# The first layer's order of work: one tile's maxima, exponentials and V product in one step, and the second chunk projected ahead of the first scores

**Profiler page.** How to read it: one execution, slowest core, us unless ns; L and a number is a source line. 1 busy time by engine, 2 the same in 40 slices (tenths; PEclk the granted TensorE clock), 3 DMA queues, 4 the chain that set the end, 5 groups by cost and what they waited for, 6 DMA issues and landing times.

```text
span 381.6 us, 6146 instructions; the slowest of 8 cores (372.7 to 381.6 us)
## 1 busy us (share of the span) xinstructions
PE 295.3 (77%) x2228; PEld 221.9 (58%) x2228; DVE 241.2 (63%) x506; ACT 170.5 (45%) x322; POOL 118.4 (31%) x207
## 2 busy tenths in 40 slices
PE   1264790876398548999997999989898989898994
PEld 0253780866297448877876888955565344434353
DVE  3453480588298728395468789848896887878023
ACT  3141261374239325144452456432333657575760
POOL 4043253005441644446345764424352000000000
PEclk9996697789679868899999999999999999999998
DMA  7545899858886998803427343795102910000001
GB/s 129 124 93 108 145 79 155 183 103 141 185 142 148 125 215 168 114 5 102 93 50 193 116 111 103 173 245 136 25 0 50 188 32 0 2 3 0 2 2 57
DMA packets 100577, 38.57 MB, mean 101 GB/s; under 512 B 78229, under 2 KB 96282, under 8 KB 100162
## 3 DMA queue, kind: packets, MB, share of 16 engines
q1 hardware_dynamic: 98018, 33.94, 46.0%
q10 hardware_dynamic: 2304, 4.20, 4.6%
q0 software_dynamic: 224, 0.03, 0.2%
HBM read 28.79 MB, written 9.22 MB: 100 GB/s over the span
## 4 chain that ended last, share of the span: by engine, by line
PE 42%; DVE 20%; DMA 14%; ACT 9%; issue 8%; SPq 3%; POOL 2%; ACTq 0%; POOLq 0%
PE PS L1101 23%; DMA scr_qk<-piece 5%; DVE nmp L893 4%; DMA piece<-scr_qk 4%; ACT piece L1081 3%; PE PS L1300 3%; DMA xs<-in_x 3%; PE PS L1263 3%; PE PS L1159 3%; PE PS L1287 3%; DVE piece L833 2%; DVE piece L724 2%; PE PS L1178 2%; DMA piece<-scr_c 2%; SPq L524 2%
## 5 line engine op out<-in xcount | busy, mean ns | idle before, releaser
L1101 PE MATMUL PS<-xb,piece 128*128 128x512 f32 (+1 forms) x336 | 80.5, 386 | 11.1 <-DVE xb L724 8.6
L1101 PEld LDWEIGHTS PS<-xb,piece 128*128 128x128 f32 x336 | 58.3, 203 | 21.6 <-DVE xb L724 9.0
L893 DVE TENSOR_REDUCE nmp<-PS 128x1 f32<-128x512 f32 (+1 forms) x96 | 53.4, 596 | 17.9 <-PE PS L1266 16.6
L1081 ACT ACTIVATE piece<-PS 128x1024 f32<-128x1024 f32 (+3 forms) x64 | 41.9, 705 | 19.5 <-PE PS L1290 11.7
L1101 PE MATMUL PS<-piece,piece 128*128 128x512 f32 (+1 forms) x216 | 47.9, 369 | 0.0
L823 DVE TENSOR_REDUCE nm<-PS 128x4 f32<-128x512 f32 x32 | 20.0, 684 | 34.3 <-PE PS L1159 34.3
L1159 PE MATMUL PS<-piece,piece 104*128 104x128 bf16 x128 | 16.8, 297 | 30.7 <-DMA piece<-scr_qk 19.1
L711 POOL TENSOR_TENSOR piece<-piece,piece 128x512 fp32r<-128x512 f32 x20 | 30.2, 1511 | 31.1 <-ACT piece L1047 31.1
L1101 PEld LDWEIGHTS PS<-piece,piece 128*128 128x128 f32 x216 | 36.9, 209 | 4.7
L1263 PE MATMUL PS<-piece,piece 103*128 103x512 bf16 (+1 forms) x96 | 31.6, 350 | 4.6 <-DVE nmp L893 1.7
L1159 PEld LDWEIGHTS PS<-piece,piece 104*128 104x128 bf16 x128 | 14.1, 122 | 32.4 <-issue 24.6
(11 more groups left out here) (150 smaller groups left out, 543.1 us busy)
## 6 DMA issues: line engine op xcount, KB each, us to landing
scr_qk<-piece SPq DMA_DIRECT2D x8, 384.0 KB, 7.9
piece<-scr_qk SPq DMA_DIRECT2D x16, 192.0 KB, 4.0
piece<-in_w_gate SPq DMA_DIRECT2D x10, 256.0 KB, 4.7
piece<-in_w_up SPq DMA_DIRECT2D x10, 256.0 KB, 4.6
piece<-in_w_down SPq DMA_DIRECT2D x10, 256.0 KB, 5.4
piece<-scr_qk SPq DMA_DIRECT2D x16, 128.0 KB, 3.7
scr_c<-piece ACTq DMA_DIRECT2D x8, 256.0 KB, 2.7
piece<-scr_c SPq DMA_DIRECT2D x8, 256.0 KB, 3.8
```

The costliest lines, as they stand in the source:

```text
L893: V.tensor_reduce(nmp[:, hh, i, part:part + 1], PS[:, BANK[event], 0:a_width(i, part)], AX.X, ALU.max).then_inc(s["a_maxed"], 1)
L1081: A.activation(PT[n % 2][:, 2 * p:2 * p + 2, 0:w], PS[:, 2 * p:2 * p + 2, 0:w], ACT.Exp, scale=SCALE).then_inc(s["p_ready"], 1)
L1101: last = M.matmul(to, left(a, k), right(z, k), start=start and n == 0, stop=stop and n + 1 == len(passes))
```

**Timings so far.**

| | before |
|---|---|
| time, median of 3 | 382.24 us |
| the profiled execution: its own time | 383.31 us |
| its span on the slowest core | 381.6 us |
| TensorE busy | 295.3 us (77%) |
| VectorE busy | 241.2 us (63%) |
| ScalarE busy | 170.5 us (45%) |
| GpSimd busy | 118.4 us (31%) |
| chain that ended last | TensorE 42%, VectorE 20%, DMA 14%, ScalarE 9%, issue 8% |

**Reference program.**

```python
# x: (4, 1024, 256); 16 heads of 16
xn = layernorm(x)
q, k, v = split(xn @ W_qkv + b_qkv)
attn = softmax(q k^T / 4)          # over the 16 heads of one token: einsum 'bshd,bsgd->bshg'
ctx  = attn @ v
gate = sigmoid((xn @ Wq^T) @ routers^T)       # 255 gates of a tree of depth 8
leaf = product of gate or 1 - gate along each of 256 paths
x = x + ctx @ W_out + b_out + (leaf @ leaf_values) @ Wout_w^T + Wout_b
xn = layernorm(x)                  # second layer
x = x + causal_attention(xn)       # 16 heads over 1024 tokens
      + experts(xn)                # 2 shared halves and 8 experts, top 2 by the router
```

**Patch.** Step i now holds the maxima, the exponentials and the V product of tile i, and the context's normalisation and output of tile i-1; there is one step less. `qk0` of a later chunk is made one side at a time in two successive steps, and a later tile's `stack0` comes in the step before its maxima, at that step's head. The second chunk (tiles 2 and 3) is normalised, projected and split ahead of the first stacks, with parts tiles of its own (the new pair in the experts' area), so its copies don't wait for the first chunk's stores. The folding of weights (`fold`, before a part of `weights0`) stands behind it and takes four banks of the ring. The logits and the experts are cut in at `low1` of tile 3, which now stands in step 5.

The diff, without the renaming of semaphores:

```diff
@@ -135,37 +135,36 @@
         if 0 <= j < TB:
             order.extend([(kind, 0, Q4 * j + b) for b in range(Q4)] if quads else [(kind, 0, j)])
 
-
-    chunk = i // CH + (2 if i % CH else 1)
-    odd, even = ((i % CH == p) * (chunk < NCH) for p in (1, 0))
-    tiles, sides = range(CH * chunk, CH * (chunk + 1)), (2 * chunk, 2 * chunk + 1)
+    even = i % CH == 0
+    enter = [n for n in range(i + 2 * CH, i + 3 * CH) if even and n < TB]
+    side = [CH * ((i + 3) // CH) + even] * (0 < i and (i + 3) // CH < NCH)
+    if i + 1 >= 2 * CH or i == 0:
+        for n in (CH, CH + 1) if i == 0 else (i + 1,):
+            of("stack0", n)
     of("max0", i, True)
-    of("norm1", i - 3)
     of("neg0", i)
-    of("exp0", i - 1, True)
-    order += [("norm0", 0, j) for j in tiles] * odd
-    of("ctx0", i - 2)
-    of("leafT0", i - 1)
-    of("llow0", i - 1)
-    order += [("qk0", 0, u) for u in sides] * even
-    of("clow0", i - 2)
-    if i + 1 >= TB - CH:
-        of("stack0", i + 1)
+    of("leafT0", i)
+    order += [("qk0", 0, u) for u in side]
+    of("norm1", i - 2)
+    of("negT0", i)
+    of("llow0", i)
+    of("ctx0", i - 1)
     of("vg0", i + 1)
-    of("turn1", i - 3)
-    order += [("turn0", 0, j) for j in tiles] * odd
-    of("pv0", i - 1)
-    of("cload0", i - 1)
-    order += [("split0", 0, u) for u in sides] * even + [("low0", 0, j) for j in tiles] * odd
-    of("low1", i - 3)
-    of("out0", i - 2)
-    of("add0", i - 2)
-    of("negT0", i)
-    of("stats1", i - 2)
     of("tree0", i + 1)
+    of("turn1", i - 2)
+    of("low1", i - 2)
+    of("exp0", i, True)
+    of("clow0", i - 1)
     of("vload0", i + 1)
-    if CH <= i + CH < TB - CH:
-        of("stack0", i + CH)
+    order += [("split0", 0, u) for u in side]
+    of("out0", i - 1)
+    order += [("norm0", 0, n) for n in enter]
+    of("pv0", i)
+    of("cload0", i)
+    order += [("turn0", 0, n) for n in enter]
+    of("add0", i - 1)
+    of("stats1", i - 1)
+    order += [("low0", 0, n) for n in enter]
     return order
 
 
@@ -240,19 +239,20 @@
     first = range(CH)
     enter = lambda tiles: [(e, 0, j) for e in ("norm0", "turn0") for j in tiles]
     low = lambda tiles: [("low0", 0, j) for j in tiles]
-    alone = enter(first) + [("weights0", 0, 0)] + low(first) + [("weights0", 0, 1)]
-    alone += [("qk0", 0, 0), ("qk0", 0, 1), ("split0", 0, 0), ("split0", 0, 1), ("weights0", 0, 2)] + [("stack0", 0, j) for j in first]
-    alone += [("vg0", 0, 0), ("tree0", 0, 0), ("vload0", 0, 0), ("stats0", 0, 1)] + enter(range(CH, 2 * CH)) + low(range(CH, 2 * CH))
-    for i in range(OWN + 2):
-        alone += slot(i) + ([("wload0", 0, 0)], [], [("wload", 0, 0)], [("wload", 0, 1)], [], [])[i]
-        if i >= WW:
-            n = i - WW
+    second = range(CH, 2 * CH)
+    alone = enter(first) + [("weights0", 0, 0)] + low(first) + [("qk0", 0, 0), ("qk0", 0, 1), ("split0", 0, 0), ("split0", 0, 1)]
+    alone += enter(second) + low(second) + [("weights0", 0, 1), ("qk0", 0, 2), ("qk0", 0, 3)] + [("stack0", 0, j) for j in first]
+    alone += [("split0", 0, 2), ("split0", 0, 3), ("fold", 0, 0), ("vg0", 0, 0), ("tree0", 0, 0), ("vload0", 0, 0), ("stats0", 0, 1)]
+    for i in range(OWN + 1):
+        alone += slot(i) + ([("wload0", 0, 0)], [("wload", 0, 0)], [("wload", 0, 1)], [], [])[i]
+        if i >= WW - 1:
+            n = i - WW + 1
             alone += [("wload", 0, n + 1)] * (n > 0) + [("WH", 0, n), ("WL", 0, n)]
-    alone.insert(alone.index(("exp0", 0, Q4)), ("weights0", 0, 3))
-
-    rest = [e for i in range(OWN + 2, TB + 3) for event in slot(i)
-            for e in [event] + [None] * (3 if i > TB and event[0] in ("ctx0", "clow0", "add0", "norm1", "turn1") else 0)]
-    cut = rest.index(("low1", 0, OWN - 1)) + 7
+    alone.insert(alone.index(("clow0", 0, 0)), ("weights0", 0, 3))
+
+    rest = [e for i in range(OWN + 1, TB + 2) for event in slot(i)
+            for e in [event] + [None] * (3 if i >= TB and event[0] in ("ctx0", "clow0", "add0", "norm1", "turn1") else 0)]
+    cut = rest.index(("low1", 0, OWN - 1)) + 1
     alone += rest[:cut] + [("logits", 0, 0)]
     beside = rest[cut:]
 
@@ -283,10 +284,12 @@
         turn = 0
         for event in part:
             if event[0] in LAST_READ:
-                bank[event] = ring[turn % len(ring)]
-                turn += 1
-                before[event] = [last[bank[event]]] if bank[event] in last else []
-                last[bank[event]] = event
+                taken = [ring[(turn + k) % len(ring)] for k in range(FOLDS if event[0] == "fold" else 1)]
+                turn += len(taken)
+                bank[event] = taken[0]
+                before[event] = [last[n] for n in taken if n in last]
+                last.update((n, event) for n in taken)
+                assert taken == list(range(taken[0], taken[0] + len(taken)))
             elif event in KEPT:
                 before[event] = [last[n] for n in KEPT[event] if n in last]
     return bank, before
@@ -363,7 +366,7 @@
         rq_r, wout_r, lw_r = (take([2, KD, D], F32R) for _ in range(3))
         KS0, QS0 = [take([CH, Q4, H, UT], BF16)], [take([CH, Q4, H, UT], BF16)]
         XF0 = [take([CH, Q4, KD, UT]) for _ in range(2)]
-        parts0 = [take([CH, Q4, 3, KD, UT], BF16) for _ in range(2)]
+        parts0 = [[take([CH, Q4, 3, KD, UT], BF16) for _ in range(2)]]
         V0 = [take([GT, 32]) for _ in range(2)]
         nrT = [take([P], BF16) for _ in range(2)]
         Vt = [take([H, DK]) for _ in range(2)]
@@ -409,6 +412,9 @@
         braw = take([5 * D], rows=1)
         blow = take([4 * D], F32R, rows=1)
 
+        free[0] = experts_at
+        parts0.append([take([CH, Q4, 3, KD, UT], BF16) for _ in range(2)])
+
         free[0] = hidden_at
         KS0.append(take([CH, Q4, H, UT], BF16))
         QS0.append(take([CH, Q4, H, UT], BF16))
@@ -552,14 +558,14 @@
                     ch, side = divmod(n, 2)
                     sp.wait_ge(s["split_ready"], n + 1)
                     sp.dma_start(scr_qk0[ch, side].rearrange("j c a d h b t -> (d h) (j c a) (b t)"),
-                                 parts0[side].rearrange("p j c a b t -> p (j c a) (b t)")).then_inc(s[("partsq_stored", "partsk_stored")[side]], 16)
+                                 parts0[ch == 1][side].rearrange("p j c a b t -> p (j c a) (b t)")).then_inc(s[("partsq_stored", "partsk_stored")[side]], 16)
                 elif kind == "stack0":
                     ch, j = divmod(n, CH)
                     buf = buffer0(n)
                     sp.wait_ge(s["partsq_stored"], 16 * (ch + 1))
                     sp.wait_ge(s["partsk_stored"], 16 * (ch + 1))
                     if ch == 1:
-                        sp.wait_ge(s["low_done"], 2)
+                        sp.wait_ge(s["folds_read"], 1)
                     elif ch > 1:
                         sp.wait_ge(s["e0_scored"], Q4 * (LAST_IN_PLACE[n] + 1))
                     for dst, side in ((KS0[buf], 1), (QS0[buf], 0)):
@@ -643,11 +649,11 @@
             G.tensor_scalar(ones_r[:, :], ident[:, :], 0.0, 1.0, ALU.mult, ALU.add).then_inc(s["consts_ready"], 1)
             G.memset(bias_r[:, :].bitcast(F32), 0.0).then_inc(s["zeros_ready"], 1)
             power(0, CH, 1)
+            power(CH, CH, 2)
             pool.wait_ge(s["blow_ready"], 1)
             G.dma_start(bias_r[1:2, :], blow.bitcast(F32)).then_inc(s["bias_ready"], 16)
             for i in range(2):
                 G.memset(V0[i][:, :, DK:32], 1.0).then_inc(s["ones_ready"], 1)
-            power(CH, CH, 2)
             step.did(G.memset(mask_q[:, :], 0.0))
             step.did(G.memset(mask_k[:, :], 0.0))
 
@@ -938,8 +945,10 @@
                 elif kind == "qk0":
                     ch, side = divmod(n, 2)
                     act.wait_ge(s["qk_done"], n + 1)
-                    if ch >= 1:
+                    if ch >= 2:
                         act.wait_ge(s[("partsq_stored", "partsk_stored")[side]], 16 * ch)
+                    elif ch == 1:
+                        act.wait_ge(s["split_ready"], n - 1)
                     got = PS[:, BANK[event], :].rearrange("p (b j t) -> p b j t", b=KD, j=CH)
                     if n == 0:
                         act.wait_ge(s["bcols_loaded"], 16)
@@ -1013,6 +1023,9 @@
                     A.copy(clT[n % 2][:, 0, KD:2 * KD, :], in_blocks(PS[:, BANK[event], 0:D])).then_inc(s["lhigh_ready"], 1)
                 elif kind == "WH":
                     act.wait_ge(raw_loaded[n % 2], 48 * (n // 2 + 1))
+                    if n == 0:
+                        act.wait_ge(s["partsq_stored"], 2 * 16)
+                        act.wait_ge(s["partsk_stored"], 2 * 16)
                     if n == WW - 1:
                         act.wait_ge(s["bias_ready"], 16)
                     elif n >= WW:
@@ -1110,10 +1123,10 @@
                 event = (kind, g, n)
                 for sem, count in bank_reads(event):
                     pe.wait_ge(sem, count)
-                if kind == "weights0" and n == 2:
-
```

(33 more changed lines are left out.)

**Outcome.** The edit cost 9.2% of the run time.

The changed kernel takes 417.81 us, the median of 4 runs (414.50 to 419.26), against 381.86 us before on the same chip: 1.092 times as long, 95% interval [1.088, 1.097]. That is 36 us slower where 16 us faster was forecast. The profiled execution took 419.26 us, with a span of 417.5 us. In some executions one die of the chip runs at a lower granted clock and the time is some per cent longer; the ratios here leave these executions out on both sides.

A forecast was written before the change was run, and what follows sets the result against it. Between 30 and 157 us, DRAM round trips and engine order were taken as the bound, not TensorE's arithmetic. Experts 26 us earlier less 10 us of moved work gave 16 us gained: 366 us, between 354 and 378.

The forecast's parts named there:

- About 16 us a tile: Early tiles' closed loop through DRAM: named parts 8.9 us plus an estimated 7, hardly better than 16.0 before.
- The experts' stage starts near 127 us, 26 us earlier: Start of the experts: 41 + 5 x 16 + 6, near 127 us instead of 153.4, as one step fewer is needed.
- a delay of 1 to 2 us: First scores: may come 1 to 2 us later, since chunk 1's store meets chunk 0's loads.
- About 10 us of work moved beside the experts: Behind the experts' start, TensorE almost full: one tile's work, about 10 us, moves there and is subtracted from the gain.
- the waits for stacked keys and queries: TensorE ahead of later chunks' scores: the 11.6 us wait goes nearly whole, the later waits (19.1 us in three stretches) shrink.
- the other side: Early tiles and experts: loop of 20 us a tile, moved work stalls experts, about 387 us; slower by over 1%: 0.08.

**Why the prediction was wrong.**

**The main cause.** The reordered steps make a tile's way serial. Before, the exponentials of a step belonged to the tile whose maxima had been found a step ago, and the output to the tile before that; every wait had a step's other work in front of it. After, maxima, negation, turn, exponentials and V product of one tile follow one another in every engine's order, and the context of the tile before must be back from DRAM ahead of the exponentials. The price stands in two places. The first is the first two steps: from the scores of tile 0 to those of tile 2 it takes 50.7 us, where it took 27.3, and TensorE is idle for 25.9 us of them, not for 11.7; the longest wait, 14.8 us, is that of the first output projection, which now stands ahead of tile 1's V product, for the converted weights. From tile 2 to tile 5 the pace is nearly that of before, 51.7 us against 49.6, and the step that is saved gives most of the delay back, so that the logits begin 7.5 us late. The second is the stretch between the logits and the second layer's first key projection, 97 us instead of 68: the earlier start of the experts leaves more of the first layer beside them and puts more of the experts ahead of the keys (60 of their 100 events, not 53), and TensorE works there at a mean granted clock of 0.90, not 0.97. Of the 36 us that are lost, 29 appear here, in part because a tile less is done when the logits begin. With only the experts' start put a step later, as much is done by then as before the change (825 matmuls and 821): there the logits begin 13.4 us later than before the change and the keys 22.4 us later.

That the new schedule of the steps is responsible is shown: with the second chunk projected early and the steps as before, the kernel took 383.17 us, 1.003 times the kernel before, and with the reordered steps 417.81 us, 1.092 times. How it divides is shown in part. With the experts alone started a step later the ratio was 1.062 (two executions, no interval). With the output and the experts a step later it was 1.064, with the V load also behind the context load in the queue 1.056, with the weights' conversion also ahead of the first normalisation 1.037. So of the first of these three steps back the later start of the experts can be all, the queue's share is small and not certain (the intervals overlap), and the conversion's 7 us are measured side by side (403.4 and 396.4 us).

**What wasn't parted.** The last 3.4 points, between the kernel with all three moves and the one with the early chunk alone, go with the maxima and exponentials in one step, with the rest of the step's new order, and with the point at which the experts are cut in, directly behind the second layer's input of tile 3 in the former, six events later in the latter. TensorE's waits for the negated maxima, 18.1 us in eight places, would point to the exponentials; but the kernel with the three moves reaches the logits at 154.0 us, where the kernel before reached them at 153.4, and loses its time behind them, 80.9 us to the first key projection instead of 68.0. Which of the three it is stays open: a run that puts only the exponentials back, or only the point of the cut, was not made, and moving the turn alone changed nothing (1.092 again).

**"About 16 us a tile."** This is the step that failed first: a loop of 8.9 us of named parts and 7 for the rest, the same for all five steps from the first scores to the experts. The loop was seen and its named parts were sized well: store 2.2, load 3.8 and exponentials 2.4 us on the page after. But the estimate of 7 us for the rest put side by side what stands in line. Missing were the first output projection, which TensorE's order has ahead of the V product and which waits for the context and the remaining weights (14.8 us once); V's own store to DRAM, 7 to 8 us of the chain for tiles 0 and 1, since a next tile's V no longer has a step's time; VectorE's negation in the line; and the queue, in which a context's request waits behind a V's. The five steps took 102.3 us, not 80. They weren't slow alike: the first two took 21.0 and 29.7 us, the next three 17.2 each. So the estimate of the pace came near once the steps ran; what it had no term for is the start, where the context's return, the remaining weights' conversion and V's first stores stand in line. (Loading these weights earlier changed nothing, 1.097; converting them earlier brought 7 us in the kernel with the longer way of the output.)

**"The experts' stage starts near 127 us, 26 us earlier."** It started 7.5 us later, at 160.8. The sum was first scores at 41, five steps of 16, and 6 us behind them. The first scores stood at 39.8 (a delay of 1 to 2 us had been feared, they came 1.2 us sooner), the five steps took 22.3 us more than reckoned, and the 6 us were 18.7, with a wait of 8.5 us for the second layer's input of tile 3; before the change the same stretch, from the last tile's scores to the logits, had taken 11.4. And the start was the wrong thing to reckon with. With the V load behind the context load the logits began 7.1 us sooner and the profiled execution was 4 us shorter; with the experts a step later they began 6 us later and it was 11 us shorter. What the end follows is the first key projection: the time behind it stays at 160 to 165 us in all the kernels traced here, though a varying part of the experts is left for it.

**"About 10 us of work moved beside the experts."** The stretch that took it became 28.8 us longer, the larger part of the loss, not 10. The term was too small, and sized as work, not as stalls. From the logits to the keys 549 matmuls ran, not 415, in 97 us, not 68. TensorE was busy 88.1 us against 64.7, idle 8.9 against 3.3. Work put ahead of the keys is gained behind them only if TensorE sets the time there, and 33 matmuls fewer left 159 us where there had been 160; what does set the time there wasn't looked into.

**The clock.** The forecast had no term for it. The same matmuls kept TensorE busy for 20.5 us longer. Taken over stretches of 2 us, busy time times granted clock adds up to 276 us before and 283 us after; so I estimate that the clock is some 14 of the 20.5, about as much as the 15.4 us of added idle time, and the other 6 stay open. A wait of 8.5 us ends in front of the logits; this is the stretch around it (columns as in the windows above, the granted clock third from the end).

```profile
156.00:160.00 4.00, 0.00 (x0) 0.00 (x0) 2.18 (x2) 1.49 (x6) 0.00 (x0) 0.55 0.69 118
160.00:164.00 4.00, 3.16 (x15) 3.19 (x16) 0.42 (x1) 0.24 (x1) 3.01 (x14) 0.50 0.34 41
164.00:168.00 4.00, 4.00 (x27) 4.00 (x28) 0.00 (x0) 0.83 (x3) 1.03 (x3) 0.50 0.35 33
168.00:172.00 4.00, 4.00 (x19) 3.04 (x19) 0.69 (x1) 1.75 (x3) 0.00 (x0) 0.75 0.00 0
```

0.50 is the lower level, 1.2 GHz. TensorE, idle before, is busy from 160.8 on and is still granted half its clock until about 170; the logits take 5.25 us where they took 2.82. In the stretches that follow the granted clock is lower again behind waits of 3.1 us (from 219), 3.9 (from 281) and 2.1 (from 304), whereas before the change the clock stands at 1.00 in every 4 us from 164 to 370 us. The Trainium skill, "TensorE: Matmul & The Clock Gate", part 1, has the array throttled by default and released by activity; the trace agrees.

**What was right.** That the waits for stacked keys and queries would go: they went, from 19.1 and 11.6 us to 0.8. They were not the bound: the early projection alone, with the steps as before, shortened the wait in front of tile 2 from 11.6 to 8.1 us and brought the logits forward by 5.1 us, at an unchanged 383 us. And the way in which the time would end on the other side was named: a loop of 20 us a tile, with the moved work stalling the experts. It was priced at 387 us, without the clock and with too little work moved; and that five steps came to 20.5 us in the mean is luck in part, since no loop of 20 us ran evenly: two slow first steps made the mean.

**What to carry to other kernels.**

A software pipeline's lag is not latency to be saved. Before a stage is drawn into the step of the one that feeds it, write down every engine's and every queue's order of one step, and add up what then stands in line between two returns of the same tile, trips through DRAM and one-time work included; if the sum is above the present step, the change can lose, however many DMA waits it removes. Do the sum for the first steps by themselves, where one-time loads and conversions stand in line and no other tile's work covers them. Look in the trace for the point that the end follows (here the first key projection, not the start of the experts), and where TensorE waits, read the granted clock behind the wait as well: here it cost about as much as the waits did.

**What the runs showed of the hardware.**

The first instruction of VectorE's negation, on 128x16 values, usually takes 0.18 us. In three of the changed kernel's steps it took 2.0, 3.4 and 2.6, as GpSimd was subtracting an expert's weights. Timeline, kernel after:

```profile
111.02 3.44 POOL L701 TENSOR_TENSOR piece<-piece,piece 128x1536 fp32r<-128x1536 f32 x1 [2.86 <-ACT piece L1033]
...
112.51 1.99 DVE L753 TENSOR_SCALAR ns<-nm 128x16 bf16<-128x16 f32 x1
...
127.47 3.43 POOL L701 TENSOR_TENSOR piece<-piece,piece 128x1536 fp32r<-128x1536 f32 x1 [0.88 <-ACT piece L1033]
127.49 3.44 DVE L753 TENSOR_SCALAR ns<-nm 128x16 bf16<-128x16 f32 x1
...
131.72 0.22 PE L1180 MATMUL PS<-identb,ns 128*128 128x128 bf16 x1 [3.66 <-DVE ns L756]
```

Both times VectorE's instruction ends within 0.1 us of GpSimd's (114.50 and 114.46, 130.93 and 130.90): the small one is held until the large one is done. Before the change this happened too, to the cast of the same negation (3.37 us at 108.7, beside 3.48 us of GpSimd from 108.56), but there the turn that needs the result stood at the end of the step; now TensorE waits for it. The three come to some 7.5 us more than their 0.18 us each. The Trainium skill, "SBUF — State Buffer", section "Who interferes with whom", says that the two engines share a pair of ports under an exclusive lock, for which VectorE's copies, casts and tensor-scalar operations can contend; the trace agrees.

A wait inside the queue that issues DMAs holds every request behind it. In the kernel with the output a step longer, the context load of tile 0 was issued at 80.1 us, behind a V load that had waited for its 8.2 us store, and TensorE stood still for 17.5 us, in which the load (6.0 us) and the conversion of the remaining weights also lie.
